# Mixing stage: VectorE combines a tile's products ahead of the reciprocal of the tile before, GpSimd sums a tile's squares ahead of the unit vector of the tile before

## The chip, the cores and the metric

The kernel runs on one core of a Trainium2 chip. A core has TensorE (PE, matmuls), VectorE (DVE), ScalarE (ACT), GpSimd (POOL) and SyncE (SP, which issues DMAs here); each works through its own instructions in program order, and semaphores order them among each other. The metric is the device time of one execution in microseconds (us), lower is better.

## The reference

A recommendation tower for 1024 rows: two encoders (2048 to 2048 to 4 nodes of 512 values, a real and an imaginary part), attention among the 4 nodes, an output projection, a complex mixing matrix per node, an interference between the 4 nodes, and a small dense head. What matters here is the part from the projection to the interference:

```
attn_r = out_r @ Wo_r.T + bo_r ;  attn_i = out_i @ Wo_i.T + bo_i
R = attn_r @ int_Wr.T - attn_i @ int_Wi.T        (per node n, 512x512 weights)
I = attn_r @ int_Wi.T + attn_i @ int_Wr.T
phase = arctan2(Ii*Rj - Ri*Ij, Ri*Rj + Ii*Ij)    (all pairs i, j of nodes)
f = cos(phase) * strength
```

The cosine of the angle between two complex numbers is the product of their unit vectors, so the kernel stores, beside R and I, the unit vector (R, I) / sqrt(R^2 + I^2) of every element.

## The kernel before

Three stages stand ahead of the one that is changed or behind it: the encoder, the attention, then `mixing_stage`, then `top_stage`. All products are made of float32 split into a high and a low part, three matmuls each (`mm3`, L38 to L40).

`mixing_stage` has 8 steps (4 nodes, 2 halves of 512 rows). A step has two parts. In the projection, PE makes 8 banks `wo_ps` (12 matmuls each) from `ot_hi`, `ot_lo`; ACT and DVE turn each into the split operands `at_hi`, `at_lo`. In the mixing proper, the step's 4 tiles of 128 rows follow: for tile i PE makes 3 products of 12 matmuls (`k_ps`, 5 banks in turn). Steps 0, 2, 4 and 6 begin a new node; for them ACT (L1179 to L1181), POOL (`weights`: `low_of_dif`, `low_of_sum`, `combine(n, dt)`) and DVE also split new weights during the projection.

After PE, a tile i goes through this chain, each step on one engine:

- ACT `k1_to_sbuf` (L1212) copies the third product to `ri_out`. It waits for the unit vector of tile i-2, which reads the same buffer.
- DVE `combine` (L1313, L1315) makes I and R from the other two products. Only then may PE refill the banks.
- ACT stores `ri_out` (L1218), then `squares` (L1224): R^2 and I^2. It waits until the unit vector of tile i-2 is stored, since that lies in the same buffer.
- POOL `squares_sum` (L1129): the sum.
- ACT `root` (L1231, L1232): a mask of zeros, which is stored (L1236), and the root.
- DVE `reciprocal` (L1320).
- POOL `unit_vector` (L1134, L1136): two multiplications.
- ACT `store_unit` (L1242): a DMA of 512 KB to `units`.

`ri_out` and `unit` have two buffers each, used in turn by even and odd tiles. ACT's order for tile i is: two pieces of the next step's input to high parts (`high_of_out`, L1188), `root(i-1)`, `store_unit(i-2)`, `k1_to_sbuf(i)`, `store(i)`, `squares(i)`. The squares of a step's last tile stand behind the next step's projection. DVE's order for tile i is: two low parts of the next step's input (`low_of_out`, L45), `reciprocal(i-1)`, `combine(i)`; at a step's end the split of the next projection (`attn_low`, L1302, L1300) follows. In the last step there is no next input; instead pieces of the head's weights are split on ACT and DVE.

Nothing plans the order: it is the order in which each engine's block is written.

Of the kernel before, what the change touches and what calls it, by code (L numbers as in the profile page):

```python
# [939 lines left out]
def mixing_stage(nc, o_dram, w_o, b_o, w_int, r_dram, u_dram, z_dram, ids, tables, idx, strength,  # L940
                 w_head, w_top2, head_hi, head_lo, head_raw, top2_both, top2_raw, unit_0, zero_0):

    T = 4
    HALF = BT // T
    STEPS = N * HALF
# [18 lines left out]
    with ExitStack() as ctx:  # L964
# [56 lines left out]
        def k_bank(i, q):  # L1021
            return k_ps[:, (3 * i + q) % K_BANKS]
# [63 lines left out]
        @block.gpsimd  # L1086
        def _(pool):
            def combine(n, dt):

                nth = 4 * n + dt  # L1090
                for m in range(2):
                    pool.wait_ge(w_in[2 * dt + m], 16 * (n + 2))
                if nth >= 2:
                    pool.wait_ge(sum_lo_made, nth - 1)
                re, im = w_raw[:, 2 * dt], w_raw[:, 2 * dt + 1]
                nc.gpsimd.tensor_tensor(w_sum[:, dt % 2], re, im, ALU.add).then_inc(combined, 1)
                pool.wait_ge(combined, 2 * nth + 1)
                nc.gpsimd.tensor_tensor(im, im, re, ALU.subtract).then_inc(combined, 1)

            def low_of_dif(n, dt):  # L1100
                pool.wait_ge(wi_hi_made, 12 * n + 3 * dt + DIF + 1)
                low_part(nc.gpsimd, wi_lo[:, DIF, dt], w_raw[:, 2 * dt + 1], wi_hi[:, DIF, dt]).then_inc(dif_lo_made, 1)

            def low_of_sum(n, dt):
                pool.wait_ge(wi_hi_made, 12 * n + 3 * dt + SUM + 1)
                low_part(nc.gpsimd, wi_lo[:, SUM, dt], w_sum[:, dt % 2], wi_hi[:, SUM, dt]).then_inc(sum_lo_made, 1)

            nc.gpsimd.memset(tiny[:], TINY).then_inc(consts_in, 1)
            nc.gpsimd.memset(one[:], 1.0).then_inc(consts_in, 1)
            for i in range(PARTS):  # L1110
                pool.wait_ge(wo_hi_made, i + 1)
                low_part(nc.gpsimd, wo_lo[:, i // DT, i % DT], w_raw[:, i], wo_hi[:, i // DT, i % DT]
                         ).then_inc(wo_lo_made, 1)
            def weights(n):
                low_of_dif(n, 0)
                low_of_dif(n, 1)
                low_of_sum(n, 0)
                low_of_sum(n, 1)
                combine(n, 2)
                low_of_dif(n, 2)  # L1120
                combine(n, 3)
                low_of_dif(n, 3)
                low_of_sum(n, 2)
                low_of_sum(n, 3)

            def squares_sum(i):
                wait_unit(pool, i, SQUARED)
                of = unit[:, i % 2]
                nc.gpsimd.tensor_tensor(of[:, 0], of[:, 0], of[:, 1], ALU.add).then_inc(unit_steps[i % 2], 1)  # L1129

            def unit_vector(i):
                wait_unit(pool, i, INVERTED)
                of, by = unit[:, i % 2], ri_out[:, i % 2]
                nc.gpsimd.tensor_tensor(of[:, 1], by[:, 1], of[:, 0], ALU.mult).then_inc(unit_steps[i % 2], 1)  # L1134
                wait_unit(pool, i, UNIT_I)
                nc.gpsimd.tensor_tensor(of[:, 0], by[:, 0], of[:, 0], ALU.mult).then_inc(unit_steps[i % 2], 1)  # L1136

            def gather(t, f):
                pool.indirect_dma_start(
                    out=strength[:, t, f * N:(f + 1) * N], out_offset=None, in_=tables[f],  # L1140
                    in_offset=bass.IndirectOffsetOnAxis(ap=idx[:, t, f:f + 1].bitcast(U32), axis=0),
                ).then_inc(gathered, 16)

            combine(0, 0)
            combine(0, 1)
            for step in range(STEPS):
                n, half = step // HALF, step % HALF
                if half == 0:
                    weights(n)
                elif n + 1 < N:  # L1150
                    combine(n + 1, 0)
                    combine(n + 1, 1)
                if step == 0:
                    pool.wait_ge(ids_in, 16)
                for f in range(N):
                    gather(step, f)
                if step:
                    squares_sum(step * T - 1)
                    unit_vector(step * T - 1)
                for t in range(T - 1):  # L1160
                    squares_sum(step * T + t)
                    if step + 1 < STEPS or t < T - 2:
                        unit_vector(step * T + t)
            squares_sum(TILES - 1)
            unit_vector(TILES - 2)
            unit_vector(TILES - 1)
            pool.wait_ge(gathered, 16 * BT * N)
# [116 lines left out]
        @block.vector  # L1284
        def _(dve):
            def low_of_out(step, part):
                ri, et = part // DT, part % DT
                dve.wait_ge(ot_hi_made, step * PARTS + part + 1)
                low_part(nc.vector, ot_lo[:, ri, et], o_raw[:, part % O_SLOTS], ot_hi[:, ri, et]).then_inc(ot_lo_made, 1)

            def low_of_re(n, dt):
                dve.wait_ge(wi_hi_made, 12 * n + 3 * dt + RE + 1)
                low_part(nc.vector, wi_lo[:, RE, dt], w_raw[:, 2 * dt], wi_hi[:, RE, dt]).then_inc(re_lo_made, 1)

            def attn_low(step, dt, ri):
                j = step * PARTS + 2 * dt + ri
                bank = wo_ps[:, j % WO_BANKS]
                dve.wait_ge(at_hi_made, 3 * (step * DT + dt) + 2 + ri)
                if ri:
                    nc.vector.scalar_tensor_tensor(both[:], bank, bo[:, ri, dt:dt + 1], both[:],  # L1300
                                                   ALU.add, ALU.add).then_inc(both_made, 1)
                nc.vector.scalar_tensor_tensor(at_lo[:, ri, dt], bank, bo[:, ri, dt:dt + 1],  # L1302
                                               at_hi[:, ri, dt].bitcast(F32),
                                               ALU.add, ALU.subtract).then_inc(at_lo_made, 1)

            def both_low(step, dt):
                dve.wait_ge(both_hi_made, step * DT + dt + 1)
                low_part(nc.vector, at_lo[:, OF_SUM, dt], both[:], at_hi[:, OF_SUM, dt]).then_inc(both_lo_made, 1)

            def combine(i):  # L1310
                dve.wait_ge(k1_out, i + 1)
                out = ri_out[:, i % 2]
                nc.vector.tensor_tensor(out[:, 1], out[:, 0], k_bank(i, 0), ALU.add).then_inc(ri_made, 1)  # L1313
                dve.wait_ge(ri_made, 2 * i + 1)
                nc.vector.tensor_tensor(out[:, 0], out[:, 0], k_bank(i, 1), ALU.subtract).then_inc(ri_made, 1)  # L1315

            def reciprocal(i):
                wait_unit(dve, i, ROOTED)
                q = unit[:, i % 2, 0]
                nc.vector.reciprocal(q, q).then_inc(unit_steps[i % 2], 1)  # L1320

            def low_of_head(t):
                for group, i in HEAD_LOWS[t]:
                    hi, lo, raw = head_piece(group, i)
                    dve.wait_ge(head_hi_made, group * DT + i + 1)
                    low_part(nc.vector, lo, raw, hi)

            dve.wait_ge(consts_in, 18)
            for part in range(PARTS):
                low_of_out(0, part)  # L1330
            for step in range(STEPS):
                n, half = step // HALF, step % HALF
                for dt in range(DT):
                    attn_low(step, dt, 0)
                    attn_low(step, dt, 1)
                    both_low(step, dt)
                    if half == 0:
                        low_of_re(n, dt)
                for t in range(T):
                    if step + 1 < STEPS:  # L1340
                        low_of_out(step + 1, 2 * t)
                        low_of_out(step + 1, 2 * t + 1)
                    i = step * T + t
                    if i + 1 == TILES:
                        combine(i)
                        reciprocal(i - 1)
                        reciprocal(i)
                    else:
                        if i:
                            reciprocal(i - 1)  # L1350
                        combine(i)
                        if step + 1 == STEPS:
                            low_of_head(t)

        @block.tensor
        def _(pe):
# [684 lines left out]
```

## Time and profile before

| | us |
|---|---|
| median of 3 runs | 3124.16 (3121.68 to 3124.28) |
| the profiled execution | 3123.89 |
| its span in the trace | 3122.1 |
| PE busy | 2974.7 (95%) |
| DVE, ACT, POOL busy | 1447.2, 1449.1, 1302.3 |
| the steps of mixing, from the first mixing product (2342) to the last (2795) | about 453 |

Busy shares are averages over four stages with different limits; what bounds one of them is read from that stage's own waits. In the rows, L12 is a line of the kernel before, "idle before" in brackets is the idle time of that engine ahead of the instruction and what ended it, and a matmul's end is modelled (its successor may start before it).

### The profile page before, as it was taken

What the parts mean: (1) busy time and instruction counts of PE and PEld (TensorE: products, weight loads), DVE (VectorE), ACT (ScalarE), POOL (GpSimd) and SP (SyncE); (2) the same over time, 40 slices, a digit from 0 to 9 for tenths busy, and PEclk for the clock granted to TensorE, in tenths of its full rate; (3) what the DMA queues carried; (4) which work ended last, traced back from release to release, by engine and by line L of the source; (5) the groups of instructions that cost most, each with busy time, mean ns of one, the idle gap of its engine ahead of it and who ended that gap; (6) DMA issues with size and microseconds to landing.
All of it is one profiled execution on the core that took longest, in us unless ns stands there. A gap on an engine that the chain in (4) does not pass through costs nothing. (4 is left out here: it accounts for less than half of the span.)

```text
span 3122.1 us, 44781 instructions
## 1 busy us (share of the span) xinstructions
PE 2974.7 (95%) x14416; PEld 2459.2 (79%) x14416; DVE 1447.2 (46%) x1716; ACT 1449.1 (46%) x2261; POOL 1302.3 (42%) x1020
## 2 busy tenths in 40 slices
PE   8999999999999999999799999999979999976997
PEld 6888888888888888888688888888867777753776
DVE  1004433102001443300466666667656676669994
ACT  3223645423223463632465665665644554442443
POOL 4444444444444444444333244231344554535220
PEclk9999999999999999999999999999989999988998
DMA  4333333533333233333422233222134434344330
GB/s 152 98 108 98 95 109 118 176 121 115 98 95 111 92 97 124 118 121 119 142 68 68 67 77 78 69 74 54 43 118 137 147 107 146 132 169 198 156 132 7
DMA packets 234463, 339.83 MB, mean 109 GB/s; under 512 B 20224, under 2 KB 127104, under 8 KB 230656
## 3 DMA queue, kind: packets, MB, share of 16 engines
q1 hardware_dynamic: 208576, 281.76, 29.0%
q10 hardware_dynamic: 24768, 56.73, 4.7%
q8 instruction: 60, 0.98, 0.1%
q0 software_dynamic: 1024, 0.07, 0.1%
q14 instruction: 35, 0.29, 0.0%
HBM read 265.08 MB, written 73.40 MB: 108 GB/s over the span
## 5 line engine op out<-in xcount | busy, mean ns | idle before, releaser
L45 POOL TENSOR_TENSOR w_lo<-w_raw,w_hi 128x512 fp32r<-128x512 f32 x548 | 714.6, 1307 | 793.1 <-ACT w_hi L181 792.8
L181 ACT CAST w_hi<-w_raw 128x512 fp32r<-128x512 f32 x548 | 339.4, 623 | 849.1 <-PE enc_mm L40 833.4
L38 PE MATMUL enc_mm<-x_hi,w_hi 128*128 128x512 f32 x1664 | 650.5, 391 | 13.1 <-DVE x_lo L45 12.4
L39 PE MATMUL enc_mm<-x_lo,w_hi 128*128 128x512 f32 x1664 | 648.4, 390 | 0.0
L40 PE MATMUL enc_mm<-x_hi,w_lo 128*128 128x512 f32 x1664 | 648.3, 390 | 0.0
L38 PEld LDWEIGHTS enc_mm<-x_hi,w_hi 128*128 128x128 f32 x1664 | 313.0, 188 | 79.7 <-DVE x_lo L45 12.9
L45 POOL TENSOR_TENSOR s_lo<-s_raw,s_hi 128x512 fp32r<-128x512 f32 x128 | 162.1, 1309 | 487.3 <-ACT s_hi L533 487.3
L39 PEld LDWEIGHTS enc_mm<-x_lo,w_hi 128*128 128x128 f32 x1664 | 313.1, 188 | 65.7 <-issue 1.0
L40 PEld LDWEIGHTS enc_mm<-x_hi,w_lo 128*128 128x128 f32 x1664 | 313.0, 188 | 65.3
L38 PE MATMUL proj_ps<-s_hi,wq_hi 128*128 128x512 f32 x512 | 208.0, 406 | 12.8 <-POOL s_lo L45 11.8
L40 PE MATMUL proj_ps<-s_hi,wq_lo 128*128 128x512 f32 x512 | 201.3, 393 | 0.0
L38 PE MATMUL enc_mm<-h_hi,w_hi 128*128 128x512 f32 x512 | 200.8, 392 | 0.0
L39 PE MATMUL proj_ps<-s_lo,wq_hi 128*128 128x512 f32 x512 | 200.6, 392 | 0.0
L40 PE MATMUL enc_mm<-h_hi,w_lo 128*128 128x512 f32 x512 | 199.2, 389 | 0.0
L39 PE MATMUL enc_mm<-h_lo,w_hi 128*128 128x512 f32 x512 | 199.2, 389 | 0.0
L299 DVE TENSOR_TENSOR acc<-acc,norm 128x512 f32<-128x512 f32 x64 | 86.7, 1355 | 209.7 <-ACT norm L187 209.7
L315 DVE TENSOR_TENSOR acc<-acc,pre_r 128x512 f32<-128x512 f32 x32 | 31.8, 995 | 305.9 <-ACT pre_r L203 305.9
L38 PE MATMUL k_ps<-wi_hi,at_hi 128*128 128x512 f32 x384 | 154.4, 402 | 11.1 <-issue 5.5
L39 PE MATMUL k_ps<-wi_lo,at_hi 128*128 128x512 f32 x384 | 153.9, 401 | 0.0
L40 PE MATMUL k_ps<-wi_hi,at_lo 128*128 128x512 f32 x384 | 153.5, 400 | 0.0
L38 PE MATMUL proj_ps<-wq_hi,s_hi 128*128 128x256 f32 x512 | 144.9, 283 | 0.0
L39 PE MATMUL proj_ps<-wq_lo,s_hi 128*128 128x256 f32 x512 | 144.9, 283 | 0.0
(213 smaller groups left out, 6053.9 us busy)
## 6 DMA issues: line engine op xcount, KB each, us to landing
w_raw<-w_enc SPq DMA_DIRECT2D x548, 256.0 KB, 2.6
s_raw<-s_both SPq DMA_DIRECT2D x128, 256.0 KB, 3.7
s_both<-s_out ACTq DMA_DIRECT2D x64, 256.0 KB, 2.2
attended<-o_sb SPq DMA_DIRECT2D x128, 128.0 KB, 2.6
o_raw<-attended SPq DMA_DIRECT2D x64, 256.0 KB, 4.2
mixed<-ri_out ACTq DMA_DIRECT2D x32, 512.0 KB, 2.6
units<-mix_unit ACTq DMA_DIRECT2D x32, 512.0 KB, 5.3
unit<-units SPq DMA_DIRECT2D x8, 2048.0 KB, 8.3
```

Source lines behind the costliest of these rows:

```text
L38: nc.tensor.matmul(out, w_hi, x_hi, start=start, stop=False, **more)
L39: nc.tensor.matmul(out, w_hi, x_lo, start=False, stop=False, **more)
L40: return nc.tensor.matmul(out, w_lo, x_hi, start=False, stop=stop, **more)
L45: return engine.tensor_tensor(lo, full, hi.bitcast(F32), ALU.subtract)
L181: nc.scalar.copy(w_hi[:, ch], w_raw[:, ch]).then_inc(w_hi_made, 1)
L299: nc.vector.tensor_tensor(acc2[:], acc2[:], norm[:, 0], ALU.add).then_inc(sq_summed, 1)
L315: nc.vector.tensor_tensor(acc[:], acc[:], pre[ENC[g]][:, f, :], ALU.add).then_inc(summed, 1)
```

## The change

DVE: for the second to fourth tile of a step, `combine(i)` now stands ahead of `reciprocal(i-1)`; for the first tile of a step the order stays, and for the very last tile it was already so. POOL: `squares_sum` of the second and third tile of a step stands ahead of `unit_vector` of the tile before, and the vector of the third tile follows at the end of the step. No instruction is added or removed; lines of the changed file below the edits are one or two higher.

```
@@ POOL
                 for t in range(T - 1):
                     squares_sum(step * T + t)
-                    if step + 1 < STEPS or t < T - 2:
-                        unit_vector(step * T + t)
+                    if t:
+                        unit_vector(step * T + t - 1)
+                if step + 1 < STEPS:
+                    unit_vector(step * T + T - 2)
@@ DVE
                     i = step * T + t
+                    if t == 0 and i:
+                        reciprocal(i - 1)
+                    combine(i)
+                    if t:
+                        reciprocal(i - 1)
                     if i + 1 == TILES:
-                        combine(i)
-                        reciprocal(i - 1)
                         reciprocal(i)
-                    else:
-                        if i:
-                            reciprocal(i - 1)
-                        combine(i)
-                        if step + 1 == STEPS:
-                            low_of_head(t)
+                    elif step + 1 == STEPS:
+                        low_of_head(t)
```

DVE, the third and fourth tile of a step that another step follows, before (ri_out<-ri_out,k_ps are the two instructions of `combine`; mix_unit_steps_0 and _1 are the semaphores of even and odd tiles):

```order
400 L45 TENSOR_TENSOR head_lo<-o_raw,head_lo 128x512 [waits ot_hi_made] x2
401 L1320 RECIPROCAL mix_unit<-mix_unit 128x512 [waits mix_unit_steps_1]
402 L1313 TENSOR_TENSOR ri_out<-ri_out,k_ps 128x512 [waits k1_out]
403 L1315 TENSOR_TENSOR ri_out<-ri_out,k_ps 128x512 [waits ri_made]
404 L45 TENSOR_TENSOR head_lo<-o_raw,head_lo 128x512 [waits ot_hi_made] x2
405 L1320 RECIPROCAL mix_unit<-mix_unit 128x512 [waits mix_unit_steps_0]
406 L1313 TENSOR_TENSOR ri_out<-ri_out,k_ps 128x512 [waits k1_out]
407 L1315 TENSOR_TENSOR ri_out<-ri_out,k_ps 128x512 [waits ri_made]
408 L1302 SCALAR_TENSOR_TENSOR at_lo<-wo_ps,bo,at_hi 128x512 [waits at_hi_made]
```

And the same place now:

```order
400 L45 TENSOR_TENSOR head_lo<-o_raw,head_lo 128x512 [waits ot_hi_made] x2
401 L1315 TENSOR_TENSOR ri_out<-ri_out,k_ps 128x512 [waits k1_out]
402 L1317 TENSOR_TENSOR ri_out<-ri_out,k_ps 128x512 [waits ri_made]
403 L1322 RECIPROCAL mix_unit<-mix_unit 128x512 [waits mix_unit_steps_1]
404 L45 TENSOR_TENSOR head_lo<-o_raw,head_lo 128x512 [waits ot_hi_made] x2
405 L1315 TENSOR_TENSOR ri_out<-ri_out,k_ps 128x512 [waits k1_out]
406 L1317 TENSOR_TENSOR ri_out<-ri_out,k_ps 128x512 [waits ri_made]
407 L1322 RECIPROCAL mix_unit<-mix_unit 128x512 [waits mix_unit_steps_0]
408 L1304 SCALAR_TENSOR_TENSOR at_lo<-wo_ps,bo,at_hi 128x512 [waits at_hi_made]
```

Each reciprocal moved behind the two instructions of the next tile's products; the last of them now stands directly ahead of the first split of the next projection.

POOL, the first three tiles of a step, before (L1129 is the sum of squares, L1134 and L1136 the two halves of the unit vector):

```order
111 L1129 TENSOR_TENSOR mix_unit<-mix_unit 128x512 [waits mix_unit_steps_0]
112 L1134 TENSOR_TENSOR mix_unit<-ri_out,mix_unit 128x512 [waits mix_unit_steps_0]
113 L1136 TENSOR_TENSOR mix_unit<-ri_out,mix_unit 128x512 [waits mix_unit_steps_0]
114 L1129 TENSOR_TENSOR mix_unit<-mix_unit 128x512 [waits mix_unit_steps_1]
115 L1134 TENSOR_TENSOR mix_unit<-ri_out,mix_unit 128x512 [waits mix_unit_steps_1]
116 L1136 TENSOR_TENSOR mix_unit<-ri_out,mix_unit 128x512 [waits mix_unit_steps_1]
117 L1129 TENSOR_TENSOR mix_unit<-mix_unit 128x512 [waits mix_unit_steps_0]
118 L1134 TENSOR_TENSOR mix_unit<-ri_out,mix_unit 128x512 [waits mix_unit_steps_0]
119 L1136 TENSOR_TENSOR mix_unit<-ri_out,mix_unit 128x512 [waits mix_unit_steps_0]
120 L1096 TENSOR_TENSOR mix_w_sum<-unit 128x512 [waits sum_lo_made,mix_w_in_1,mix_w_in_0]
```

And now:

```order
111 L1129 TENSOR_TENSOR mix_unit<-mix_unit 128x512 [waits mix_unit_steps_0]
112 L1129 TENSOR_TENSOR mix_unit<-mix_unit 128x512 [waits mix_unit_steps_1]
113 L1134 TENSOR_TENSOR mix_unit<-ri_out,mix_unit 128x512 [waits mix_unit_steps_0]
114 L1136 TENSOR_TENSOR mix_unit<-ri_out,mix_unit 128x512 [waits mix_unit_steps_0]
115 L1129 TENSOR_TENSOR mix_unit<-mix_unit 128x512 [waits mix_unit_steps_0]
116 L1134 TENSOR_TENSOR mix_unit<-ri_out,mix_unit 128x512 [waits mix_unit_steps_1]
117 L1136 TENSOR_TENSOR mix_unit<-ri_out,mix_unit 128x512 [waits mix_unit_steps_1]
118 L1134 TENSOR_TENSOR mix_unit<-ri_out,mix_unit 128x512 [waits mix_unit_steps_0]
119 L1136 TENSOR_TENSOR mix_unit<-ri_out,mix_unit 128x512 [waits mix_unit_steps_0]
120 L1096 TENSOR_TENSOR mix_w_sum<-unit 128x512 [waits sum_lo_made,mix_w_in_1,mix_w_in_0]
```

The unit vectors of the first and second tile each moved behind the sum of the next tile; the work on the next node's weights stays behind all of them.

## Rows read from the trace of the kernel before

**Rows 1.** PE's waits in the mixing stage: us in total, times, longest

```profile
PE wo_ps L38 <- DVE at_lo L1302: 9.7, 8, 1.8
PE k_ps L38 <- DVE ri_out L1313: 3.7, 2, 2.6
```

**Rows 2.** Timeline of ACT, tiles 5 to 7: start, us, engine, line, operation

```profile
2416.22 0.59 ACT L1212 COPY ri_out<-k_ps 128x512 f32<-128x512 f32 x1 [1.99 <-PE k_ps L40]
...
2419.53 1.06 ACT L1224 ACTIVATE mix_unit<-ri_out 128x1024 f32<-128x1024 f32 x1 [2.72 <-DMA units<-mix_unit]
...
2423.13 0.45 ACTq L1242 DMA_DIRECT2D units<-mix_unit  x1
...
2428.62 1.06 ACT L1224 ACTIVATE mix_unit<-ri_out 128x1024 f32<-128x1024 f32 x1 [3.41 <-DMA units<-mix_unit]
...
2432.23 0.44 ACTq L1242 DMA_DIRECT2D units<-mix_unit  x1
2433.02 0.59 ACT L1212 COPY ri_out<-k_ps 128x512 f32<-128x512 f32 x1 [0.59 <-PE k_ps L40]
...
2437.56 0.62 ACT L1179 CAST wi_hi<-unit 128x512 fp32r<-128x512 f32 x1 [3.95 <-DVE ri_out L1315]
```

**Rows 3.** Timeline of DVE, tiles 5 to 7 and the projection behind them

```profile
2423.37 3.35 DVE L1320 RECIPROCAL mix_unit<-mix_unit 128x512 f32<-128x512 f32 x1 [0.25 <-ACT mix_unit L1232]
...
2436.40 0.69 DVE L1315 TENSOR_TENSOR ri_out<-ri_out,k_ps 128x512 f32<-128x512 f32 x1
2440.41 0.75 DVE L1302 SCALAR_TENSOR_TENSOR at_lo<-wo_ps,bo,at_hi 128x512 fp32r<-128x512 f32 x1 [3.33 <-ACT at_both L1201]
...
2443.12 1.81 DVE L45 TENSOR_TENSOR wi_lo<-unit,wi_hi 128x512 fp32r<-128x512 f32 x1
...
2460.77 0.69 DVE L45 TENSOR_TENSOR wi_lo<-unit,wi_hi 128x512 fp32r<-128x512 f32 x1
```

**Rows 4.** Timeline of POOL, the same tiles and the weights behind them

```profile
2420.67 1.29 POOL L1129 TENSOR_TENSOR mix_unit<-mix_unit 128x512 f32<-128x512 f32 x1 [0.30 <-ACT mix_unit L1224]
...
2428.17 1.30 POOL L1136 TENSOR_TENSOR mix_unit<-ri_out,mix_unit 128x512 f32<-128x512 f32 x1
...
2437.28 1.30 POOL L1136 TENSOR_TENSOR mix_unit<-ri_out,mix_unit 128x512 f32<-128x512 f32 x1
...
2443.08 1.31 POOL L45 TENSOR_TENSOR wi_lo<-unit,wi_hi 128x512 fp32r<-128x512 f32 x1 [3.26 <-ACT wi_hi L1179]
2444.34 3.01 POOL L45 TENSOR_TENSOR wi_lo<-mix_w_sum,wi_hi 128x512 fp32r<-128x512 f32 x2
```

**Rows 5.** Timeline of ACT, tiles 9 to 11 and the projection behind them

```profile
2483.26 1.06 ACT L1224 ACTIVATE mix_unit<-ri_out 128x1024 f32<-128x1024 f32 x1 [5.05 <-DMA units<-mix_unit]
...
2486.86 0.45 ACTq L1242 DMA_DIRECT2D units<-mix_unit  x1
...
2492.47 1.06 ACT L1224 ACTIVATE mix_unit<-ri_out 128x1024 f32<-128x1024 f32 x1 [4.46 <-DMA units<-mix_unit]
```

**Rows 6.** Timeline of DVE, the projection behind tile 11

```profile
2502.70 0.75 DVE L1302 SCALAR_TENSOR_TENSOR at_lo<-wo_ps,bo,at_hi 128x512 fp32r<-128x512 f32 x1 [1.77 <-ACT at_both L1201]
```

**Rows 7.** Timeline of PE, a stretch at the lower clock

```profile
2578.74 0.63 PE L38 MATMUL k_ps<-wi_hi,at_hi 128*128 128x512 f32 x1
2579.16 0.63 PE L39 MATMUL k_ps<-wi_lo,at_hi 128*128 128x512 f32 x1
...
2581.25 0.39 PE L38 MATMUL k_ps<-wi_hi,at_hi 128*128 128x512 f32 x1
2581.48 0.40 PE L39 MATMUL k_ps<-wi_lo,at_hi 128*128 128x512 f32 x1
```

**Rows 8.** DMA issues of the stage: KB each, median us to landing

```profile
mixed<-ri_out ACTq DMA_DIRECT2D x32, 512.0 KB, 2.6
units<-mix_unit ACTq DMA_DIRECT2D x30, 512.0 KB, 5.4
```

**Rows 9.** Timeline of ACT, the last tile

```profile
2794.74 0.59 ACT L1212 COPY ri_out<-k_ps 128x512 f32<-128x512 f32 x1 [0.36 <-ACT mix_unit L1232]
```

## The prediction

> **What bounds the kernel now.** The page's first two parts come first: PE is busy 95% of the span and sets the pace nearly everywhere, so an order on DVE or POOL is worth something only where PE waits for it. Then the waits of the mixing stage, PE's own: 9.7 us in 8 places for the split of a projection (`attn_low`), mostly at the seams between two steps, and 3.7 us in 2 places for the products of `combine` [rows 1]. Together 13.4 us: more than that, and what a lower clock behind a wait costs, no order of these engines can give back.
>
> Then the timeline of step 1, engine by engine. The tiles come every 9.1 us (squares of tile 5 at 2419.53, of tile 6 at 2428.62), and those squares were released by the stored unit vector of two tiles earlier, issued at 2423.13 and landed 5.4 us later [rows 2]. So a loop runs through two tiles: squares, sum, then a store of the vector *already finished* (the store of 4 comes right behind the root of 5), its landing, next squares. The reader should see that the vector itself has room: the reciprocal of 5 starts at 2423.37 [rows 3], its vector ends at 2428.17 + 1.30 = 2429.47 [rows 4], its store is issued at 2432.23 [rows 2], 2.8 us later. At the seam, `combine` of the last tile is late behind the reciprocal: its copy ended at 2433.61 [rows 2], its second instruction at 2436.40 + 0.69 = 2437.09 [rows 3], and ACT starts the next step's work at 2437.56 [rows 2].
>
> **The change part by part.** Nothing is added or taken away; 23 reciprocals move behind two DVE instructions, and on POOL 16 vectors behind one sum.
>
> *Gain.* `combine` no longer waits for the reciprocal: done 1.45 us behind its copy (two instructions of 0.69 [rows 3] and the way from ACT), for tile 7 at 2435.1 instead of 2437.09, 2.0 us sooner, if the copy comes when it came.
>
> *Loss.* The vector of i-1 now comes after the sum of i, and the sum of i after the squares of i. But ACT's `store_unit(i-2)` stands ahead of the copy of i, in order: ACT stops there until the vector is ready, and the copy, `combine` and the next squares wait behind it. The loop becomes squares, sum, vector, store, landing. Step 1 by the rows:
>
> - Tile 5: squares at 2419.53 as before, sum to 2420.67 + 1.29 = 2421.96 [rows 2, 4]. The reciprocal of 4 now follows the products of 5: 2416.22 + 0.59 + 1.45 + 3.35 = 2421.6 [rows 2, 3], about done. Vector 4: two of 1.30 [rows 4], to 2424.6. In that time DVE makes two low parts. In the trace a pair of POOL's instructions of 1.31 took 3.01 beside such a low part, 0.4 longer [rows 3, 4]; two low parts, 0.8: vector 4 at 2425.4, its store too, 2.3 later than 2423.13.
> - Tile 6: the store landed 5.4 after its issue; stores of the same size by `mixed` land in 2.6 [rows 8]. The later store has fewer transfers ahead of it; I take 4.4, nearer to its own row. Squares at 2429.8 (1.2 later), sum to 2432.25, vector 5 with the same 0.8 to 2435.7. Its store and then the copy of 7 come 3.5 us later than 2432.23.
> - Tile 7: copy 2436.2 to 2436.8, products to 2438.2: 1.1 later than 2437.09. The 2.0 gained are spent. ACT is 1.1 later with the first split, and DVE, which now has the reciprocal of 6 in front, ends it at 2441.5: `attn_low` too 1.1 later than 2440.41. POOL: vector 6 to 2444.2 instead of 2437.28 + 1.30 = 2438.58, 5.6 later; the weights behind it had 3.26 us of idle time [rows 4], so they and the mixing products that need them come 2.4 us later.
>
> There are three such seams with new weights: 7.2 us.
>
> The seams without weights, step 2 by the rows: squares of 9 at 2483.26, sum to 2485.70, vector 8 to 2489.2, store 2.3 later than 2486.86; squares of 10 at 2489.2 + 4.6 = 2493.8 instead of 2492.47 [rows 5] (5.6 less the same 1.0); sum to 2496.25, vector 9 to 2499.7, copy of 11 at 2500.2, products to 2502.2, reciprocal of 10 to 2505.5. `attn_low`, which stood at 2502.70 [rows 6] with PE waiting for it, is 2.8 us later. Three such seams: 8.4 us. The first seam (step 0 to 1) has only one late tile in front: half, 1.4. In the last step the copy of the last tile stood 0.36 behind ACT's store [rows 9] and everything after it is one chain: 3.5 us.
>
> Sum: 7.2 + 8.4 + 1.4 + 3.5 = 20.5 us. Behind a long wait PE runs some matmuls at the lower clock, 1.2 GHz instead of 2.4: 7 rows 0.43 apart instead of 0.23, 1.4 us [rows 7]. Three seams get waits of about 4 us; some of the existing slow stretches move under other waits: 3 us net. 3123.89 + 23.5 = 3147.4; the median of the runs is 0.3 above the profiled execution: 3148 us.
>
> Bounds. If the store landed in 2.6 us and POOL weren't held, step 2 gives: store at 2488.4, products of 10 at 2490.8, vector 9 at 2496.8, products of 11 at 2499.3, reciprocal 2502.65: no later than 2502.70; the weights' seam comes out level as well. So 0 at the low end. If the landing stays 5.4 and POOL is held 0.7 per low part: 5.0 and 4.6 per seam, 15 + 14 + 2.5 + 5, with 5 for the clock 41 us at the high end. I stay by the middle, since 0.4 and a landing near 5.4 have rows.
>
> On that contention the Trainium skill has a rule ("SBUF — State Buffer", Who interferes with whom): a VectorE instruction with two SBUF inputs and a GpSimd instruction that reads SBUF take one shared port in turn, and the second waits for the whole of the first. By it a vector would be held for all of a low part, 0.69 us alone [rows 3], not 0.4: 0.6 more per tile, twice per seam, some 7 us on the sum. The trace agrees that one is held, but with 0.4; I keep the row.
>
> **The rivals.**
>
> *No change (within 6 us).* The low bound: a lone store that lands in 2.6 us and a POOL that isn't held. For it: `mixed` stores do land so [rows 8]. Against: the new low parts release their input loads just ahead of the store, as before. 3125 us.
>
> *Faster.* `combine` ahead of the reciprocal frees ACT 2.0 us sooner at each seam and PE's waits go: up to 13.4 us, 3111 us. It decides where the vector comes less than 2.8 us later than now, so that ACT's store never stops for it. For it: that `combine` is late now, and PE waits for it. Against: vector 5 moves from 2429.47 to 2435, twice that room.
>
> *Heavier.* The landing stays 5.4 and PE's clock falls behind every seam: 3.4 and 3.8 per seam, 11.4 + 10.2 + 2 + 4.5 = 28, with 7 clock stretches of 1.4 about 38: 3162 us. For it: waits of 4 us are longer than any PE has in these steps now. Against: behind a wait for ACT's chain a slow PE costs nothing.
>
> **How the numbers follow.** Forecast 0.62, with its own range of 3136 to 3157; heavier 0.22; no change 0.08; faster 0.08. A measurement here can tell about 0.2%, 6 us, from no change. Slower 0.85 (forecast, heavier and a little of no change), same 0.08, faster 0.07. For 8 in 10 the range takes in the forecast's and reaches into the heavier case: 3131 to 3163 us.
>
> **What would show it.** In the profile after: ACT's copy (now L1214) waits for POOL's unit vector in tiles 2 and 3 of a step, a wait that is not there now; the reciprocals stand idle for nothing; squares of the third tile come over 10 us behind those of the second; PE's wait for `attn_low` grows from 9.7 to over 20 us while that for the products goes. The forecast is wrong if ACT's copies come as soon as before, or if the stores land in under 3.5 us, or if the seams are late and PE doesn't wait there.

## The result

The changed kernel takes 3142.03 us (median of 4 runs, 3140.07 to 3144.14); the kernel before, run beside it on the same chip, 3123.86. The ratio is 1.0058, 95% interval 1.0043 to 1.0073: slower by 18 us. The profiled execution of the changed kernel took 3140.07 us, its span 3138.3, so it stands 16.2 us behind the profiled execution of before. The measured time lies in the predicted range; the forecast was 3148 us.

**The profile after.** PE's waits for the split of a projection doubled, as they were to, but those for the products did not go [rows 1]. PE's waits in the mixing stage; us in total, times, longest:

```profile
PE wo_ps L38 <- DVE at_lo L1304: 19.8, 6, 3.9
PE k_ps L38 <- DVE ri_out L1315: 6.0, 4, 2.6
```

ACT has a wait that was not there before, its copy for the vector of two tiles earlier, and still waits for the stored vectors (64.8 us before). The same view for ACT:

```profile
ACT mix_unit L1226 <- DMA units<-mix_unit: 55.2, 18, 8.5
ACT ri_out L1214 <- POOL mix_unit L1136: 39.1, 15, 2.9
```

The timeline of ACT, tiles 5 to 7, answers to [rows 2] (squares, store of the vector, copy, squares, store, copy, the first cast of new weights):

```profile
2417.73 1.06 ACT L1226 ACTIVATE mix_unit<-ri_out 128x1024 f32<-128x1024 f32 x1 [2.44 <-DMA units<-mix_unit]
...
2423.61 0.34 ACTq L1244 DMA_DIRECT2D units<-mix_unit  x1
2424.06 0.59 ACT L1214 COPY ri_out<-k_ps 128x512 f32<-128x512 f32 x1 [2.52 <-POOL mix_unit L1136]
...
2426.74 1.06 ACT L1226 ACTIVATE mix_unit<-ri_out 128x1024 f32<-128x1024 f32 x1 [2.09 <-DMA units<-mix_unit]
...
2432.77 0.34 ACTq L1244 DMA_DIRECT2D units<-mix_unit  x1
2433.23 0.58 ACT L1214 COPY ri_out<-k_ps 128x512 f32<-128x512 f32 x1 [2.68 <-POOL mix_unit L1136]
...
2435.72 0.62 ACT L1181 CAST wi_hi<-unit 128x512 fp32r<-128x512 f32 x1 [1.91 <-DVE ri_out L1317]
```

The loop is the one that the prediction drew: squares, 5.88 us to the store (2417.73 to 2423.61), the store's landing, squares. But the store lands in 3.13 us (2423.61 to 2426.74), so squares follow squares in 9.01 us, hardly other than before (9.09, [rows 2]). On POOL and DVE the same tiles answer to [rows 3, 4]:

```profile
2420.12 1.76 POOL L1134 TENSOR_TENSOR mix_unit<-ri_out,mix_unit 128x512 f32<-128x512 f32 x1
2421.95 1.62 POOL L1136 TENSOR_TENSOR mix_unit<-ri_out,mix_unit 128x512 f32<-128x512 f32 x1
...
2438.60 1.29 POOL L1134 TENSOR_TENSOR mix_unit<-ri_out,mix_unit 128x512 f32<-128x512 f32 x1 [5.86 <-DVE mix_unit L1322]
...
2441.23 3.46 POOL L45 TENSOR_TENSOR wi_lo<-unit,wi_hi 128x512 fp32r<-128x512 f32 x2
2444.64 3.00 POOL L45 TENSOR_TENSOR wi_lo<-mix_w_sum,wi_hi 128x512 fp32r<-128x512 f32 x2
2447.60 1.73 POOL L1096 TENSOR_TENSOR mix_w_sum<-unit 128x512 f32<-128x512 f32 x1
2449.41 1.28 POOL L1098 TENSOR_TENSOR unit<-unit 128x512 f32<-128x512 f32 x1
```

```profile
2434.57 0.69 DVE L1317 TENSOR_TENSOR ri_out<-ri_out,k_ps 128x512 f32<-128x512 f32 x1
2435.18 3.35 DVE L1322 RECIPROCAL mix_unit<-mix_unit 128x512 f32<-128x512 f32 x1
2438.58 0.75 DVE L1304 SCALAR_TENSOR_TENSOR at_lo<-wo_ps,bo,at_hi 128x512 fp32r<-128x512 f32 x1
```

The vector of tile 4 took 3.45 us (2420.12 to 2423.57); a vector of the kernel before took 2.67 (tile 5, 2426.80 to 2429.47). It now falls beside two low parts. At this seam the products of tile 7 and the first split come *earlier* than before (2434.57 for 2436.40, 2438.58 for 2440.41, [rows 3]). What is late is POOL: the vector of tile 6 ends at 2441.27 instead of 2438.58, the 3.26 us of idle time behind it [rows 4] are used up, and from 2438.60 POOL works without a stop until the next weights are ready. ACT's third group of casts and, behind it, PE wait for that. ACT and then PE, each first in the kernel before and then in the changed one:

```profile
2450.38 0.62 ACT L1179 CAST wi_hi<-unit 128x512 fp32r<-128x512 f32 x1 [3.08 <-POOL unit L1098]
2450.78 0.62 ACT L1181 CAST wi_hi<-unit 128x512 fp32r<-128x512 f32 x1 [5.29 <-POOL unit L1098]
```

```profile
2454.05 0.50 PE L38 MATMUL wo_ps<-head_lo,head_hi 128*128 128x512 f32 x1 [1.65 <-DVE at_lo L1302]
2454.44 0.80 PE L38 MATMUL wo_ps<-head_lo,head_hi 128*128 128x512 f32 x1 [3.87 <-DVE at_lo L1304]
```

At a seam without new weights it is DVE itself. Step 2's end, DVE (answer to [rows 6], where the split stood at 2502.70) and then PE, whose first line is of the kernel before:

```profile
2500.30 0.69 DVE L1317 TENSOR_TENSOR ri_out<-ri_out,k_ps 128x512 f32<-128x512 f32 x1
2500.91 3.35 DVE L1322 RECIPROCAL mix_unit<-mix_unit 128x512 f32<-128x512 f32 x1
2504.17 0.65 DVE L1304 SCALAR_TENSOR_TENSOR at_lo<-wo_ps,bo,at_hi 128x512 fp32r<-128x512 f32 x1
```

```profile
2503.50 0.50 PE L38 MATMUL wo_ps<-head_lo,head_hi 128*128 128x512 f32 x1 [1.23 <-DVE at_lo L1302]
...
2501.73 0.39 PE L40 MATMUL wo_ps<-head_lo,head_hi 128*128 128x512 f32 x1
2504.87 0.50 PE L38 MATMUL wo_ps<-head_lo,head_hi 128*128 128x512 f32 x1 [2.75 <-DVE at_lo L1304]
...
2505.97 0.63 PE L38 MATMUL wo_ps<-head_lo,head_hi 128*128 128x512 f32 x1
2506.39 0.63 PE L39 MATMUL wo_ps<-head_lo,head_hi 128*128 128x512 f32 x1
```

The second of the products starts 0.06 us later than before (2500.24 there), the split 1.5 us later, since the reciprocal now stands between them. Behind the wait PE's matmuls go 0.42 us apart, the 1.2 GHz level, instead of 0.23 [rows 7]; from 2504 to 2508 the granted clock was 0.66, in the kernel before 1.00. Over the stage the same 1824 matmuls kept PE busy 6.8 us longer, and PE stood idle 9.2 us longer (474.00 - 437.35 against 458.00 - 430.55); the two make up the 16 us. Window, its length, then PE, PEld, DVE, ACT and POOL busy (with the number of instructions), granted clock, DMA share and GB/s; first the kernel before, then the changed one:

```profile
2342.00:2800.00 458.00, 430.55 (x1824) 344.63 (x1824) 307.74 (x288) 221.23 (x349) 221.91 (x174) 0.98 0.40 140
```

```profile
2342.00:2816.00 474.00, 437.35 (x1824) 350.12 (x1824) 320.02 (x287) 221.16 (x347) 234.63 (x174) 0.96 0.38 136
```

The stores of the vectors (answer to [rows 8]) and POOL's two multiplications over the whole stage (for the instructions: duration in ns, least, median, longest):

```profile
units<-mix_unit ACTq DMA_DIRECT2D x32, 512.0 KB, 3.2
```

```profile
L1134 POOL TENSOR_TENSOR mix_unit<-ri_out,mix_unit x32: 1261/1442/1763, 2364.3 to 2820.3; 128x512 f32<-128x512 f32 x32
L1136 POOL TENSOR_TENSOR mix_unit<-ri_out,mix_unit x32: 1262/1600/1627, 2366.0 to 2821.7; 128x512 f32<-128x512 f32 x32
```

In the last step ACT's copy of the last tile, which stood 0.36 us behind ACT's own store [rows 9], stops for a vector too:

```profile
2810.15 0.34 ACTq L1244 DMA_DIRECT2D units<-mix_unit  x1
2810.61 0.58 ACT L1214 COPY ri_out<-k_ps 128x512 f32<-128x512 f32 x1 [2.82 <-POOL mix_unit L1136]
```

**Where the 16 us lie.** The start of the second instruction of `combine` is a mark that every tile has in every kernel. The table, worked out from the traces, says by how many us a step took longer than before, from the mark of its first tile to that of the next step's first tile (step 7: to that of its last tile). New weights come at the end of steps 1, 3 and 5. E1 to e10 are the experiments below.

```
step  changed    e1    e2    e3    e5    e7    e4    e6    e8    e9   e10
0        -0.5   5.3   0.3  -0.9  -0.9  -0.9  -0.9  -0.4  -0.1  -0.6  -0.1
1         1.8   6.6   1.8   1.1  -0.1  -0.6   6.1  -1.2  -1.5   2.0   0.9
2         2.7   4.9   1.3   0.9  -0.5  -0.3   9.1   1.2   0.7   1.3   2.5
3         2.1   6.6   1.5   1.0   0.2  -0.5   5.6   0.0  -1.2   2.5   1.1
4         2.7   4.1   1.1   2.8   1.7  -0.1   9.0   0.0   0.3   4.5   2.7
5         1.0   5.7   0.6   0.0  -0.7  -0.9   4.1  -2.4  -2.5   1.7  -0.1
6         2.8   6.2   1.4   0.8   0.9  -0.2   5.7  -1.4  -0.5   3.2   0.5
7         4.3   9.8   2.4   4.4   4.3   0.0   6.7   0.2   0.2   0.2   4.3
all      16.8  49.2  10.3  10.0   5.0  -3.5  45.3  -3.9  -4.6  14.8  11.7
```

In the changed kernel steps 1, 3 and 5 cost 4.9 us, steps 2, 4 and 6 8.2, step 7 4.3, and step 0 gains 0.5. The first mark itself came 0.98 us earlier, so the last mark comes 15.9 later, and with it the top stage. One trace is one execution: e9 has the changed kernel's order in steps 0 to 6, and its steps differ from the changed kernel's by up to 1.8 us, their sums over steps 1, 3, 5 and over 2, 4, 6 by 1.3 and 0.8. A difference of less than that in a single step shows nothing.

The mark of a step's last tile divides each step further. From the first tile to the last one, steps 1 to 6 of the changed kernel take between 0.9 us less and 0.1 more than before, and step 0 takes 1.9 less. The loss of these steps lies between the last tile's products and the next step's first tile: 2.1, 2.3 and 1.9 us behind steps 1, 3 and 5, 2.9, 2.6 and 2.9 behind steps 2, 4 and 6, 1.3 behind step 0, together 16.0. Only in step 7, which no projection follows, are the tiles themselves late.

### The profile page after: what moved, and what is told of

Its sections match the earlier page's. It is cut to its first block and busy times, and to the rows that moved or that the text cites. A ratio compares the mean times of both kernels' runs of the same rounds, so it can differ in the third digit from the quotient of the medians.

```text
span 3138.3 us, 44781 instructions
## 1 busy us (share of the span) xinstructions
PE 2981.4 (95%) x14416; PEld 2465.1 (79%) x14416; DVE 1460.2 (47%) x1716; ACT 1448.7 (46%) x2261; POOL 1315.4 (42%) x1020
## 5 line engine op out<-in xcount | busy, mean ns | idle before, releaser
L40 PE MATMUL proj_ps<-wq_hi,s_lo 128*128 128x256 f32 x512 | 145.1, 283 | 0.0
```

The costliest lines, as they stand in the source:

```text
L40: return nc.tensor.matmul(out, w_lo, x_hi, start=False, stop=stop, **more)
```

## The experiments

Ten kernels, each timed beside the kernel before. Code is shown in part; `...` marks what is left out.

**VectorE's part alone (e1), and GpSimd's part alone (e2).** One hunk of the change each:

```
e1: DVE as changed, POOL as before     (squares_sum(t); unit_vector(t))
e2: DVE as before,  POOL as changed    (squares_sum(t); unit_vector(t - 1))
```

> Only VectorE's part of the change; GpSimd keeps the old order (unit vector of i-1, then sum of squares of i). Theory A (the reciprocal behind the products makes the unit vector late, and what follows it in order waits: ScalarE's store and copy, then the sum on GpSimd): the sum of i now waits for the late vector of i-1 as well, the tiles come every 11 us, products of a step's last tile end some 2.4 us later than before, GpSimd's weights some 3.7 later: about 3150 us, worse than the whole change (3142). Theory B (GpSimd's exchange makes the vector late): without it the loss goes: 3124 us or less.

> Only GpSimd's part of the change; VectorE keeps the old order (reciprocal, then products). Theory A: the vector is 2.3 us later (behind the sum and held by the low parts), but the reciprocal and the products at the seam stand where they stood: 3122 to 3127 us, no change against 3124. Theory B (GpSimd's exchange is the cause): 3138 us or more.

E1: 3172.65 us, ratio 1.0156 (1.0142 to 1.0170). E2: 3133.68, 1.0027 (1.0016 to 1.0038). E1's direction was theory A's and its size far off; e2 lies between its two theories. In e1 POOL stands in front of the vector of i-1 and can't sum the squares of i, though they are ready. First a wait of POOL, before (window 2342:2850) and in e1 (the whole span), then e1's DVE in step 1: the products follow each other in 11.66 us.

```profile
POOL mix_unit L1134 <- DVE mix_unit L1320: 148.8, 32, 6.3
POOL mix_unit L1134 <- DVE mix_unit L1320: 210.9, 32, 10.1
```

```profile
2421.35 0.69 DVE L1315 TENSOR_TENSOR ri_out<-ri_out,k_ps 128x512 f32<-128x512 f32 x1
...
2433.01 0.69 DVE L1315 TENSOR_TENSOR ri_out<-ri_out,k_ps 128x512 f32<-128x512 f32 x1
```

So the two hunks aren't two causes that add up: by the table DVE's costs 49.2 us without POOL's, and 6.5 on top of it (16.8 for both, 10.3 for POOL's alone). In e2 POOL stands at the sum of i, 160.2 us in 25 places instead of 61.6 in 21 before, with the vector of i-1 behind it:

```profile
POOL mix_unit L1129 <- ACT mix_unit L1226: 160.2, 25, 13.1
```

**The old order at the seams (e3).** In the last tile of steps 0 to 6 the reciprocal goes ahead of the products again:

```
-                    if t == 0 and i:
+                    first = t == 0 or (t == T - 1 and i + 1 < TILES)
+                    if first and i:
                         reciprocal(i - 1)
                     combine(i)
-                    if t:
+                    if not first:
                         reciprocal(i - 1)
```

> The whole change, but the last tile of a step (the one ahead of the next projection) has its reciprocal ahead of the products again, on VectorE alone. Theory A with the seam (what PE waits for is the reciprocal that stands ahead of the first split of the next projection, and the weights on GpSimd behind the vector that comes after it): plain seams go back to about 0, seams with weights to about 0.8 below before, the last step keeps its 4 to 6 us: 3128 us. Theory C (ScalarE's stop for the late vector ahead of its copy is what PE pays): the copies come as late as in the changed kernel: 3140 us.

3133.26 us, ratio 1.0030 (1.0019 to 1.0041), 8.8 us less than the changed kernel and between the two theories. The table has 6.8 less: steps 2 and 6, which end in a seam without weights, cost 0.9 and 0.8 instead of 2.7 and 2.8, and the steps with weights behind them 0.7 to 1.1 less each; step 4 alone does not follow. Between the last tile's mark and the next step's first one the loss is gone but for 1.6 us behind step 4 (16.0 in the changed kernel, 1.6 here, over all seven seams). In exchange the products of the last tile, again behind the reciprocal, come 0.8 to 1.2 us late within most steps. So the place of that reciprocal is nearly the whole loss of the seams, and near half of the total (8.8 of 18) once the late products are set against it; the last step is as bad as in the changed kernel (4.4).

**Low parts cut short, in the changed kernel (e5) and in the one before (e7).**

```
-                low_part(nc.vector, ot_lo[:, ri, et], o_raw[:, part % O_SLOTS], ot_hi[:, ri, et]).then_inc(ot_lo_made, 1)
+                cut = slice(0, COLS if step == 0 else 8)
+                low_part(nc.vector, ot_lo[:, ri, et, cut], o_raw[:, part % O_SLOTS, cut], ot_hi[:, ri, et, cut]
+                         ).then_inc(ot_lo_made, 1)
```

> The whole change, with VectorE's low parts of the next step's input (step 1 on) cut from 512 columns to 8; the other columns keep old values, so this part of the work is left out. Theory A with contention (the unit vector's two instructions take 3.4 us instead of 2.6 because those low parts hold GpSimd): the two take 2.6 again, copies of the third and fourth tile come 0.8 and 1.6 us sooner: about 3136 us. Rival (their length is not what the seam waits for): the instructions take 2.6, and the time stays at 3141 us.

> The kernel before with the low parts of the attention's output cut to 8 columns from step 1 on (wrong values there): the counterpart to the changed kernel with the same cut, which gained 14.0 us. Theory A (the low parts cost the changed kernel more, because its vectors now fall beside them and are held): before gains at most 5 us, 3119 to 3124 us. Rival (the low parts stand in DVE's way in both kernels alike, and their cost has nothing to do with the change): before gains about 14 us too, 3110 us.

E5: 3128.03 us, ratio 1.0012 (1.0003 to 1.0021), 14.0 less than the changed kernel. E7: 3120.78, 0.9992 (0.9983 to 1.0002), 3.7 less than its before. E7 went by theory A: the low parts cost the changed kernel 10 us more than they cost before. With them gone the change still costs 7.2 us (3128.03 - 3120.78). Of the 18 us more than half thus hangs on these low parts. This share overlaps with those of e3, e9 and e10; they don't add up to 18. POOL's L1134 has a median of 1.30 us in e5 and 1.44 in the changed kernel, L1136 1.29 and 1.60. A cut low part also frees DVE, so the 10 us hold both. The low parts of the head's weights in the last step were not cut, and that step stays as it was (4.3).

**The copy without its wait (e4).** The vectors are multiplied out of their own buffer, the copy needs none of them, and the store of the vector goes behind the copy:

```
-                of, by = unit[:, i % 2], ri_out[:, i % 2]
+                of = by = unit[:, i % 2]
...
-                    wait_unit(act, i - 2, UNIT_R)
...
-                    if i >= 2:
-                        store_unit(i - 2)
...
                     k1_to_sbuf(i)
                     store(i)
+                    if i >= 2:
+                        store_unit(i - 2)
```

> The changed kernel with the unit vectors multiplied out of their own buffer instead of the products' one (so the stored unit vectors are the squares times the reciprocal, not R and I times it): ACT's copy of tile i then needs no vector of tile i-2, and the store of that vector moves behind the copy and the products' store. The squares of tile i still wait for that store. Theory A (the copy's wait is not what loses: the reciprocal ahead of the split at the seams is, and the squares wait as long): 3136 to 3141 us. Rival (the prediction's mechanism: ACT stops ahead of the copy until the vector comes, and that makes all that is late late): 3124 to 3130 us.

3174.04 us, ratio 1.0156 (1.0140 to 1.0171): both theories missed by 33 us and more. I had let the squares wait "as long"; they wait much longer, 156.1 us instead of 55.2, since the store now stands behind the next products. The waits of ACT (window 2342:2850), then its timeline in step 1:

```profile
ACT mix_unit L1225 <- DMA units<-mix_unit: 156.1, 23, 11.5
```

```profile
2423.14 1.06 ACT L1225 ACTIVATE mix_unit<-ri_out 128x1024 f32<-128x1024 f32 x1 [5.55 <-DMA units<-mix_unit]
...
2429.56 0.45 ACTq L1243 DMA_DIRECT2D units<-mix_unit  x1
2433.72 1.06 ACT L1225 ACTIVATE mix_unit<-ri_out 128x1024 f32<-128x1024 f32 x1 [6.30 <-DMA units<-mix_unit]
```

Squares follow squares in 10.58 us here, 9.01 in the changed kernel. The run changed three things (the buffer that is multiplied, the wait, the store's place), so it doesn't price the copy's wait by itself. It does show that with the store this late the loop through its issue and landing sets the pace of the tiles, and that a copy without a wait doesn't help then.

**The old order in the last step (e9).** Both engines, steps 0 to 6 as changed. POOL, then DVE:

```
-                    if t:
+                    if step + 1 == STEPS:
+                        if t < T - 2:
+                            unit_vector(step * T + t)
+                    elif t:
                         unit_vector(step * T + t - 1)
...
-                    if t == 0 and i:
+                    old = t == 0 or (step + 1 == STEPS and i + 1 < TILES)
+                    if old and i:
                         reciprocal(i - 1)
                     combine(i)
-                    if t:
+                    if not old:
                         reciprocal(i - 1)
```

> The changed kernel with the order of before in the last step alone, on both engines. By the start of the last tile's products the changed kernel lost 4.3 us in the last step; ACT's copies there wait for vectors that come behind the next tile's products and sum. Theory A (that order is the whole of it, and what lies behind the last step only follows): 4 us less, about 3138 us. Rival (the head's splits and the backlog of the seam in front hold the last step in either order): 3141 to 3142 us.

3137.95 us, ratio 1.0041 (1.0027 to 1.0055): 4.1 us less than the changed kernel, as theory A has it. The intervals of the two overlap, so the times alone don't decide; the last step does, which loses 0.2 by the table instead of 4.3.

**Only the reciprocal and the vector moved on at the seams (e10), and a version from what was learnt (e6, e8).** E10 is the changed kernel with two things moved: at the seams without weights, the reciprocal behind the next projection's first three splits, and on POOL, at the seams with them, the vector behind the first low part of the weights. E6 has that and the early products at the last tile alone; all else is as before. E8 is e6 with the changed order inside step 0.

```
                     if half == 0:
                         low_of_re(n, dt)
+                    elif dt == 0:
+                        reciprocal(step * T - 2)
...
                 low_of_dif(n, 0)
+                if n:
+                    unit_vector(n * HALF * T - 2)
                 low_of_dif(n, 1)
```

> The changed kernel with the products of a step's last tile still ahead of everything, but the reciprocal of the tile in front moved on behind the next projection's first three splits (seams without new weights), and on POOL its unit vector behind the first low part of the new weights (seams with them). Theory A (at the seams it is the late reciprocal ahead of the split, and the late vector ahead of the weights, that PE waits for, not late products): the seams give back what the old order there gave, about 7 to 9 us, 3133 to 3135 us. Rival (the vector, later still, holds the squares of the next step's first tiles, and the loss moves there): 3139 to 3145 us.

> The kernel before, but only at the last tile of a step: the products ahead of the reciprocal of the tile in front, and that reciprocal not ahead of the next projection's splits (behind its first three splits where no new weights come; at once where they come, since ACT's cast of the weights gives the room), and on POOL that unit vector behind the first low part of the weights. All other tiles as before. Theory A (in the changed kernel the early products are a gain of about 2 us at each seam, and what loses is the reciprocal standing in front of the split, and the wait of the copy inside a step): the seams get earlier, 2.0 us each at three seams with weights and 1.4 to 2 at four others, about 3112 us. Theory B (early products at a seam are worth nothing, since the chain from the late vector to the next squares ends last anyway): 3122 to 3128 us.

> The same, and in step 0 the changed kernel's order on both engines (products ahead of the reciprocal, sum ahead of the vector). In the changed kernel the second tile of step 0 was 1.9 us earlier and the step kept that. Theory A (a gain once made is carried to the end, PE sets the pace): 1.5 to 2 us under the kernel with the seams alone, about 3110 us. Rival (the loop of squares, vector and store takes it back within a step or two): the same time as the seams alone, within 0.5 us.

E10: 3135.41 us, ratio 1.0034 (1.0023 to 1.0046), 6.6 less than the changed kernel, near theory A's size. Steps 1, 3 and 5 cost 1.9 us together instead of 4.9: POOL's first low part comes ahead of the vector, and ACT's third group of casts waits 3.90 us instead of 5.29. First POOL, then ACT:

```profile
2436.81 1.30 POOL L45 TENSOR_TENSOR wi_lo<-unit,wi_hi 128x512 fp32r<-128x512 f32 x1 [3.68 <-ACT wi_hi L1183]
2438.99 1.27 POOL L1136 TENSOR_TENSOR mix_unit<-ri_out,mix_unit 128x512 f32<-128x512 f32 x1 [0.88 <-DVE mix_unit L1324]
```

```profile
2449.76 0.62 ACT L1183 CAST wi_hi<-unit 128x512 fp32r<-128x512 f32 x1 [3.90 <-POOL unit L1098]
```

Of the other seams only the last is better; behind two the rival holds: by the same mark step 3 is 3.3 us late at its first tile, 1.0 at its second and 3.9 at its third (3.9, 3.2 and 3.7 in the changed kernel), so the loss moved behind the projection. What sets it there is POOL: it waits for the moved reciprocal, its sums for the next weights and its gathers (`strength<-tbl,idx`) come later (the last gather ends at 2522.36, in the changed kernel at 2517.80), and the sum of the step's last squares, which ended at 2520.31, starts only behind them. The tile's reciprocal, and behind it the products of the next step's first tile, follow. POOL, then ACT, which waits for that sum:

```profile
2508.19 1.29 POOL L1136 TENSOR_TENSOR mix_unit<-ri_out,mix_unit 128x512 f32<-128x512 f32 x1 [10.42 <-DVE mix_unit L1324]
...
2522.38 1.30 POOL L1131 TENSOR_TENSOR mix_unit<-mix_unit 128x512 f32<-128x512 f32 x1
```

```profile
2523.71 0.72 ACT L1235 ACTIVATE mix_zero<-mix_unit,mix_one 128x512 bf16<-128x512 f32 x1 [2.37 <-POOL mix_unit L1131]
```

The sum stands 2.07 us behind its squares there and behind step 4, and 0.08 behind step 6, where no sums for new weights stand ahead of the gathers and the seam did get better; in the kernel before it stands 0.08 behind them at all three.

E6: 3120.41 us, ratio 0.9982 (0.9973 to 0.9991), 4 us faster than before, where 8 more were expected; by the table it is steps 1, 5 and 6 that gain. Theory A held at some seams and B at others; behind steps 2 and 4 the sum is late in e6 too, by 2.06 us. E8: 3119.91, 0.9985 (0.9976 to 0.9994), the same as e6: the rival.

## Why the prediction was right

*The direction and the mechanism.* From squares to the store 5.9 us were forecast (2419.53 to 2425.4), 5.88 measured. POOL is held 0.8 per vector, as forecast, and where the low parts are gone so is most of it (e5). ACT's copy stops for the vector: 15 times, 39.1 us. PE's wait for the split: "from 9.7 to over 20", measured 19.8. Two signs that the prediction named did not come. PE's wait for the products grew from 3.7 to 6.0, where I had it go, and the squares of the third tile come 9.0 us behind the second's in step 1 and 9.45 in step 2, not over 10 (of steps 1 to 6 only step 4 has more, 10.26).

*The landing, mis-sized.* Taken was 4.4 us; it was 3.1 in step 1 and 3.6 in step 2 (2489.06 to the squares at 2492.63; 5.6 before, [rows 5]), the median 3.2. "Under 3.5" was named as what would prove the forecast wrong, and of the loop inside a step it did: the products of tile 7 are not 1.1 us late, those of tile 11 not 1.3, and steps 1 to 6 lose nothing from their first tile to their last. What was right is the other half, the late reciprocal and the late vector at the step's end.

*The seams.* Against the table the forecast's terms stand so: weights 7.2, measured 4.9; no weights 8.4, measured 8.2; the first 1.4, measured -0.5; the last step 3.5, measured 4.3. That is 20.5 against 16.8. The clock was to add 3 net; in the trace the same matmuls took 6.8 us longer, and the measured steps contain it. That the term without weights fits is in part luck: beside its step's first tile the split of step 2's end is 1.2 us late (1.47 less the 0.28 by which that tile is late itself), not 2.8, with products that are 0.2 early there; the other half of that seam's 2.9 us lies behind the split, where the granted clock fell to 0.66 for 4 us, and the forecast had counted the clock apart and smaller. With weights half of the mechanism failed: "`attn_low` too 1.1 later" did not come, the split is early, with a store that lands sooner. The other half, POOL's late vector that uses up 3.26 us, carries the loss: e10, which at these seams moves that vector alone, gets 3.0 of the 4.9 us back. The vector is 3.7 us later (2441.27 - 2438.58 + 0.98), not 5.6. In step 0 the early products of the second tile gain 1.9 us that the forecast hadn't counted; the first seam itself costs 1.3.

*The low bound and the heavier case.* "If the store landed in 2.6 us and POOL weren't held", the change was to cost 0. E5 comes near both in steps 1 to 6 (landing 3.2, POOL hardly held), and there it still costs some 4 us more than e7 by the table, mostly in steps 4 and 6; why was not followed. The last step, which the low bound left out, costs another 4.3, with POOL held as in the changed kernel (1.58 to 1.62 per multiplication). The heavier case needed a landing of 5.4.

*The Trainium skill's rule* ("SBUF — State Buffer", Who interferes with whom) has the second instruction wait until the first is done. The trace agrees: the rows of single instructions in the last section show the two engines in turn. A multiplication beside a low part takes up to 1.76 us instead of 1.30, mostly 0.3 to 0.5 more and not 0.69, because the low part is already under way when it starts. The row of 0.4 was the right size; that the rule would mean 0.69 and 7 us more was my own step from it.

## What to carry to other kernels

When two engines work a chain in turn, an order that is early on one and late on the other is to be judged by the loop that it closes: here squares, sum, vector, store, landing, squares. In e1 and e4 that loop grew to 11.66 and 10.58 us; in the changed kernel it stayed at 9.01, since the later store landed sooner, and the loss stands at the ends of the steps instead. A long instruction put behind the last urgent one of a phase stands in front of the first urgent one of the next; e3 and e10 got time back at that neighbour. Moving it further on only helps as far as nothing waits there: in e10 its vector held POOL's gathers, and these the next sum. And a transfer's measured landing belongs to the traffic it met: beside the first mark the store of tile 4 went out 1.5 us later (2423.61 - 2423.13 + 0.98) and landed in 3.1 us instead of 5.5.

## What the runs showed of the hardware

The landing of the same 512 KB store went from a median of 5.3 us (before) to 3.2 (changed), and to 2.8 in e1. The store itself is the same in all three; what differs is when it is issued and what is in flight beside it. Which transfer makes the difference was not separated.

And the hold of DVE and POOL goes both ways, one instruction after the other. In step 1 of the changed kernel, two low parts on DVE and the vector of tile 4 on POOL (2420.12 to 2421.88 and 2421.95 to 2423.57, above):

```profile
2419.91 0.80 DVE L45 TENSOR_TENSOR head_lo<-o_raw,head_lo 128x512 fp32r<-128x512 f32 x1
2420.64 1.79 DVE L45 TENSOR_TENSOR head_lo<-o_raw,head_lo 128x512 fp32r<-128x512 f32 x1
```

POOL's first multiplication starts 0.21 us behind a low part and takes 1.76 us. The second low part, 0.69 alone, starts 0.52 us behind the multiplication, takes 1.79 and ends 0.55 behind it; POOL's second multiplication starts while it still runs and takes 1.62. A pair of low parts takes 1.29 us where POOL has no such instruction beside it (e10, at 2582.34), 1.98 beside the sum of squares, as in the kernel before, and 2.3 to 3.1 beside the vectors of the changed kernel. In step 1 that is hidden, since DVE waits for ACT's copy behind them (2.26):

```profile
2424.68 0.69 DVE L1315 TENSOR_TENSOR ri_out<-ri_out,k_ps 128x512 f32<-128x512 f32 x1 [2.26 <-ACT ri_out L1214]
```
